# Eight identity products of 512 columns in the four routing stages of a gated cross-attention kernel

## The chip, the cores and the metric

The kernel runs on one core of a Trainium2 chip. The metric is the device time of one execution in microseconds. Engines are called by their names in the profile: PE is TensorE (matrix products), PEld its weight loads, DVE is VectorE, ACT ScalarE, POOL GpSimd, SP the engine that issues the DMAs here.

## The reference, cut to what matters

The input is 32 sequences of 64 tokens with 128 features. Four layers follow each other, each a cross-attention and a feed-forward part, added to `x` behind a gate of `tanh`:

```python
x = x + tanh(g_xattn[0]) * decayed_sum(layernorm(x), ctx)
x = x + tanh(g_ffn[0])   * moe16(layernorm(x))        # 16 experts and a shared one
x = x + tanh(g_xattn[1]) * attention(layernorm(x), ctx)
x = x + tanh(g_ffn[1])   * moe8(layernorm(x))         # top 2 of 8 experts
x = x + tanh(g_xattn[2]) * masked_attention(layernorm(x), ctx)
x = x + tanh(g_ffn[2])   * moe4_lora(layernorm(x))
x = x + tanh(g_xattn[3]) * perceiver(ctx, layernorm(x))
x = x + tanh(g_ffn[3])   * attention_and_moe8(layernorm(x))
```

The change stands in the second feed-forward part, `moe8`: for each token the two best of eight experts are chosen and weighted, and each expert runs on the tokens that chose it.

## The kernel before

**Tiling and stages.** The 2048 tokens are cut into four blocks of 512 (`BLOCKS` = 4), each of four tiles of 128 rows. All matrices are float32. The kernel has three phases. Phase a takes each block through `ffn0` (first expert layer), `attention` and `route1`; phase b, `experts1`, runs the eight experts of `moe8` on all tokens at once; phase c takes each block through the rest. So `route1` runs four times, about 90 us apart, at 113, 206, 298 and 390 us. They are called stages 1 to 4 here.

**What route1 does.** It turns the normed rows (line 388), computes the router's scores (line 1136), and VectorE finds each token's two best experts (lines 1188 to 1199) and signals `chosen_ready`. TensorE then counts, with two products of 32 columns, how many earlier tokens chose the same expert (lines 1142 and 1143, signal `ranked`). VectorE turns the ranks into one-hot marks of row and column (lines 1203 to 1214, signal `marks_ready`), and eight products of 128 columns (line 1150) place each token's number in a table. In the meantime VectorE computes the weights (1219 to 1223); TensorE turns them (1155) and multiplies them with a bias (1159), and VectorE adds that to `x` at line 1231, which ends the stage (`route_done`). The next block's `ffn0` begins with line 388 behind that signal, then the router at 937 and the shared expert at 950 and 951.

**What is woven in.** With a next block (`more`, stages 1 to 3) its opening runs inside the stage. TensorE turns its context (741), sums it over time (781), makes the keys (439, called through `context_a.keys`) and the values (455, called through `first_values`). VectorE opens its rows in steps (`next_block`): three ahead of the router, two (lines 328 and 812) between `chosen_ready` and the wait for `ranked`, and the rest after the weights; line 815 of that rest ends in `x_done`, for which `first_values(pe, 0)` waits. In stage 4 there is none of this.

**Order.** Every engine executes its own list in the order written; engines meet at semaphores only. `keep_clock(pe, bank, n, columns=512)` issues `n` products of the identity with the first columns of a weight into a bank that nobody reads, with no wait and no signal. The kernel calls it in other places already, in the attention for example (line 593). Each product of 512 columns appears as two records in the profile. Bank 1 held the turned rows of the second pair and is free when the router's scores are done.

Of the kernel before, what the change touches and what calls it, by code (L numbers as in the profile page):

```python
# [139 lines left out]
def build(nc, args, out):  # L140
    ctx = ExitStack()
    with ctx:
# [65 lines left out]
        banks = [ctx.enter_context(nc.psum_tensor(f"bank{i}", [P, 512], F32)) for i in range(8)]  # L208
# [34 lines left out]
        def due(sem, n):  # L243

            per_block, phase = total[sem.num]
            return n + now[phase] * per_block if per_block else n

        def ahead(sem, n):

            per_block, phase = total[sem.num]  # L250
            return n + (now[phase] + 1) * per_block

        def wait_for(engine, signal):
            sem, value, *after_routing = signal
            engine.wait_ge(sem, since_routing(sem, value) if after_routing else due(sem, value))
# [120 lines left out]
        def keep_clock(pe, bank, n, columns=512):  # L376


            for _ in range(n):
                pe.matmul(bank[:, 0:columns], ident, w_x1[:, 0:columns], start=True, stop=True)  # L380

        def turn_pair(pe, flow, turn, rows, pair, bank):
            if turn == 0:
                pe.wait_ge(flow.opened, due(flow.opened, 1))
            else:
                pe.wait_ge(flow.ready, due(flow.ready, 2 * turn + pair - 1))
            for t in pair_tiles(pair):
                m = pe.transpose(bank[:, (t % 2) * P:(t % 2 + 1) * P], rows[:, t, :], ident)  # L388
            m.then_inc(flow.turned, 1)
# [5 lines left out]
        def rows_taken(pe, flow, turn, pair=1):  # L395
            pe.wait_ge(flow.taken, due(flow.taken, 2 * turn + pair + 1))
# [382 lines left out]
        def sum_over_time(pe):  # L779
            pe.wait_ge(squared, ahead(squared, 1))  # L780
            pe.matmul(banks[2][:, :], k_const["decay"], decaying, start=True, stop=True).then_inc(summed, 1)

        def first_values(pe, half):
            if half == 0:
                pe.wait_ge(x_done, ahead(x_done, 1))
            else:
                pe.wait_ge(kv1.k_ready, ahead(kv1.k_ready, 1))
            kv1.values(pe, half, banks[2 + half])
# [301 lines left out]
        def route1(i, prev, turn_no):  # L1090
# [18 lines left out]
            def body(block, routed, half_ready, sig_ready, comb_ready, combT_done, combT_ready, bias_done, chosen_ready,  # L1109
                     ranked, marks_ready, placed, route_done):  # L1110
                @block.sync
                def _(sp):
                    sp.wait_ge(flow_a.opened, due(flow_a.opened, 1))
                    sp.wait_ge(context_a.turned, due(context_a.turned, 1))
                    if more:
                        load_rows(sp, i + 1)
                        load_context(sp, context_a, i + 1)
                    else:
                        load_context(sp, context_c, 0)
                        load_masks(sp, 0)  # L1120
                    sp.wait_ge(flow_a.ready, due(flow_a.ready, 4))
                    sp.dma_start(rows1_dram[1 + TOK * i:1 + TOK * i + TOK, :].rearrange("(t p) d -> p t d", p=P),
                                 xn[:, :, :]).then_inc(rows1_stored, 16)

                @block.tensor
                def _(pe):
                    wait_for(pe, prev.bank0)
                    wait_for(pe, prev.all_used)
                    for pair in range(2):
                        turn_pair(pe, flow_a, turn_no, xn, pair, banks[pair])  # L1130
                    if more:
                        context_a.turn(pe, banks[3])
                        sum_over_time(pe)
                    rows_taken(pe, flow_a, turn_no)
                    for t in range(TILES):
                        m = pe.matmul(banks[6][:, t * 8:(t + 1) * 8], xnT[:, t * P:(t + 1) * P], k_f1["wr"],
                                      start=True, stop=True)
                    m.then_inc(routed, 1)
                    if more:
                        context_a.keys(pe, banks[3])  # L1140
                    pe.wait_ge(chosen_ready, due(chosen_ready, 1))
                    pe.matmul(banks[7][:, 0:32], k_const["tri"], chosen, start=True, stop=False)
                    pe.matmul(banks[7][:, 0:32], ones[:, :], counts[:, 0:TILES, :], start=False,
                              stop=True).then_inc(ranked, 1)
                    if more:
                        first_values(pe, 0)
                        first_values(pe, 1)
                    pe.wait_ge(marks_ready, due(marks_ready, 1))
                    for n in range(2 * TILES):
                        m = pe.matmul(banks[5][:, 0:P], at_column[:, n, :], at_low[:, n, :], start=(n == 0),  # L1150
                                      stop=(n == 2 * TILES - 1))
                    m.then_inc(placed, 1)
                    pe.wait_ge(comb_ready, due(comb_ready, 1))
                    for t in range(TILES):
                        m = pe.transpose(banks[4][0:8, t * P:(t + 1) * P], comb[:, t, :], ident)
                    m.then_inc(combT_done, 1)
                    pe.wait_ge(combT_ready, due(combT_ready, 1))
                    for t in range(TILES):
                        m = pe.matmul(banks[0][:, t * D:(t + 1) * D], combT[:, t * P:(t + 1) * P], w_f1b[:, :],
                                      start=True, stop=True)  # L1160
                    m.then_inc(bias_done, 1)
# [1428 lines left out]
```

## Time and profile before

| | us |
|---|---|
| median of 3 runs | 1443.62 (1441.52 to 1445.06) |
| the profiled execution | 1443.03 |
| its span in the profile | 1441.2 |
| PE busy | 1184.6 (82%) |
| DVE busy | 959.6 (67%) |
| ACT busy | 684.3 (47%) |
| POOL busy | 356.5 (25%) |
| mean granted clock of TensorE | 0.927 of full speed |

The times of the profile are microseconds from the start of the span. A share of busy time is a mean over stages with different limits; what counts in one stage is which work ends last there. The granted clock is the share of TensorE's full 2.4 GHz that was let through: 0.50 is 1.2 GHz.

### The profile page before, as it was taken

To read this page: it belongs to the slowest core of one execution; us is meant where nothing else is said; L and a number is where in the kernel's file an instruction comes from. 1 tells how busy PE (TensorE), PEld (TensorE's weight loads), DVE (VectorE), ACT (ScalarE), POOL (GpSimd) and SP (SyncE) were. 2 spreads that over 40 slices of the span, in tenths; PEclk is the share of its full clock that TensorE was granted. 3 is DMA by queue.
4 is the path that set the end of the run, shared out by engine and by line. 5 is a ranking of instruction groups with operands and counts; after the bars stand their busy time and mean duration, and the time that the engine had idled before them with its cause. 6 is when DMAs were issued, how large, how long until landed. Compare 5 with 4: busy or idle time off the path is not lost.

```text
span 1441.2 us, 27259 instructions
## 1 busy us (share of the span) xinstructions
PE 1184.6 (82%) x10141; PEld 804.5 (56%) x10141; DVE 959.6 (67%) x2818; ACT 684.3 (47%) x1477; POOL 356.5 (25%) x307
## 2 busy tenths in 40 slices
PE   6885977859667872789979988979988979989987
PEld 4554645546457772345656545756545746446655
DVE  3466475674744544678776868776778776878774
ACT  3351432514425542257744467644457644457642
POOL 1211311213033443015320016330016330026200
PEclk9895987969959886899999999999999999999999
DMA  9000000000024441000010000010000010000000
GB/s 337 15 2 22 2 8 15 2 18 1 8 74 126 113 102 36 1 1 2 2 26 1 1 1 1 2 34 1 2 1 1 2 34 1 9 1 2 2 1 9
DMA packets 32628, 36.63 MB, mean 25 GB/s; under 512 B 4977, under 2 KB 24954, under 8 KB 32110
## 3 DMA queue, kind: packets, MB, share of 16 engines
q1 hardware_dynamic: 30226, 30.16, 6.8%
q0 software_dynamic: 2272, 4.72, 1.5%
q8 instruction: 83, 1.36, 0.4%
q14 instruction: 47, 0.39, 0.1%
HBM read 30.14 MB, written 4.73 MB: 24 GB/s over the span
## 4 chain that ended last, share of the span: by engine, by line
PE 45%; DVE 27%; issue 13%; POOL 6%; ACT 4%; DMA 1%; DVEq 0%; POOLq 0%; ACTq 0%
PE bank L1790 4%; PE bank L1795 4%; PE bank L1582 4%; DVE work L672 3%; DVE small L671 3%; PE bank L948 3%; PE bank L2214 3%; DVE small L678 2%; POOL q_more L1426 2%; PE bank L1783 2%; PE bank L519 2%; PE bank L1826 2%; PE bank L2199 2%; DVE small L2050 2%; PE bank L527 1%
## 5 line engine op out<-in xcount | busy, mean ns | idle before, releaser
L303 POOL TENSOR_TENSOR root<-variance,minus_half 128x2 f32<-128x2 f32 (+1 forms) x68 | 53.7, 789 | 655.9 <-DVE variance L320 413.8
L2023 POOL TENSOR_TENSOR small<-small 128x16 f32<-128x16 f32 x32 | 92.9, 2902 | 106.5 <-DVE small L2051 104.9
L1965 ACT ACTIVATE work<-work,small 128x128 f32<-128x128 f32 x256 | 78.3, 388 | 84.8 <-DVE small L2092 84.8
L393 ACT COPY xnT<-bank 128x256 f32<-128x256 f32 x56 | 20.4, 371 | 143.7 <-PE bank L388 143.6
L2050 DVE TENSOR_REDUCE small<-work 128x16 f32<-128x1024 f32 x48 | 58.4, 1217 | 42.2 <-ACT work L1929 40.6
L671 DVE TENSOR_REDUCE small<-bank 128x8 f32<-128x512 f32 x96 | 65.7, 684 | 24.4 <-PE bank L527 23.5
L1023 POOL TENSOR_TENSOR work<-work,small 128x256 f32<-128x256 f32 x64 | 46.2, 721 | 139.6 <-ACT work L997 139.6
L1795 PEld LDWEIGHTS bank<-consts,work 128*128 128x128 f32 x576 | 64.3, 141 | 29.1 <-issue 16.8
L637 ACT ACTIVATE work<-work 128x512 f32<-128x512 f32 x96 | 60.2, 630 | 40.9 <-DVE work L672 37.9
L1795 PE MATMUL bank<-consts,work 128*128 128x128 f32 x576 | 74.8, 275 | 5.2 <-DVE work L2064 2.3
L1790 PE MATMUL bank<-w_x,cxT 128*128 128x512 f32 x128 | 62.0, 606 | 17.1 <-DVE work L2064 17.1
L970 PEld LDWEIGHTS bank<-w_l,work 128*128 128x128 f32 x352 | 50.2, 190 | 39.4 <-ACT work L1004 34.8
L542 PE MATMUL bank<-consts,work 128*128 128x128 f32 x384 | 58.3, 283 | 16.3 <-ACT work L637 14.5
L2214 PEld LDWEIGHTS bank<-w_f,work 128*128 128x128 f32 x512 | 60.7, 192 | 17.9 <-issue 12.2
L542 PEld LDWEIGHTS bank<-consts,work 128*128 128x128 f32 x384 | 40.6, 141 | 53.0 <-ACT work L637 39.1
L672 DVE TENSOR_TENSOR work<-bank,small 128x512 f32<-128x512 f32 x96 | 66.4, 692 | 3.3
L2214 PE MATMUL bank<-w_f,work 128*128 128x128 f32 x512 | 62.5, 276 | 6.2 <-DVE xn L2296 5.8
L1051 DVE TENSOR_TENSOR work<-bank,work 128x256 f32<-128x256 f32 x64 | 27.2, 425 | 59.5 <-POOL work L1023 59.5
L644 ACT COPY work<-bank 128x512 f32<-128x512 f32 x96 | 54.0, 586 | 24.7 <-PE bank L542 23.4
L948 PE MATMUL bank<-w_l,xnT 128*128 128x512 f32 x128 | 65.5, 594 | 0.0
L1783 PE MATMUL bank<-w_x,cxT 128*128 128x512 f32 x128 | 63.2, 615 | 0.0
L2258 ACT ACTIVATE work<-bank 128x512 f32<-128x512 f32 x64 | 37.0, 600 | 49.2 <-PE bank L2199 47.5
(340 smaller groups left out, 2944.9 us busy)
## 6 DMA issues: line engine op xcount, KB each, us to landing
work<-in_up_dram SPq DMA_DIRECT2D x39, 258.0 KB, 2.9
y<-work SPq DMA_DIRECT2D x9, 264.0 KB, 3.1
w_f<-in_f_dram SPq DMA_DIRECT2D x1, 2180.0 KB
w_l<-in_l_dram SPq DMA_DIRECT2D x1, 2088.5 KB, 11.0
work<-in_ctx_dram SPq DMA_DIRECT2D x8, 256.0 KB, 3.3
w_f1d<-in_f1d_dram SPq DMA_DIRECT2D x4, 512.0 KB, 7.1
w_x<-in_x_dram SPq DMA_DIRECT2D x1, 2048.0 KB
work<-in_x_dram SPq DMA_DIRECT2D x4, 256.0 KB, 3.0
```

Source lines behind the costliest of these rows:

```text
L542: m = pe.transpose(banks[4 + half][:, (c % 4) * P:(c % 4 + 1) * P], p_sb[t % 2][:, c * P:(c + 1) * P], ident)
L637: act.activation(p_sb[t % 2][:, own], s_sb[t % 2][:, own], ACT.Exp).then_inc(p_ready, 1)
L671: link(dve.tensor_reduce(mx[:, t, hs], s, AX, ALU.max))
L672: ins = dve.tensor_tensor(d, s, mx[:, t, hs].unsqueeze(2).to_broadcast([P, 8, SEQ]), ALU.subtract)
L948: m = pe.matmul(a[:, :], xt, k_l0["gu"][:, g * 512:(g + 1) * 512], start=True, stop=True)
L1783: pe.matmul(banks[2 + j][:, :], cxT[:, b, :, :], k_x3["wkv"][:, 1024 + 512 * j:1536 + 512 * j], start=True, stop=True).then_inc(v_done, 1)
L1790: pe.matmul(banks[j][:, :], cxT[:, b, :, :], half_of(k_x3["wkv"], j), start=True, stop=True).then_inc(k_done, 1)
L1795: m = pe.transpose(bank[:, (c % 4) * P:(c % 4 + 1) * P], rows[:, c * P:(c + 1) * P], ident)
L1965: ins = act.activation(s_sb[b % 2][:, c * P:(c + 1) * P], s_sb[b % 2][:, c * P:(c + 1) * P], ACT.Exp, bias=negmax[b % 2][:, c:c + 1])
L2023: pool.tensor_tensor(k_rs, k_ssq, half_power, ALU.pow).then_inc(k_rooted, 1)
L2050: link(dve.tensor_reduce(dst, sq.rearrange("p (h d) -> p h d", d=XD), AX, ALU.add))
L2214: m = pe.matmul(y_of(e)[:, t, :], gT[2 * e + c][:, t * P:(t + 1) * P], k_f3["w2"][:, (2 * e + c) * D:(2 * e + c + 1) * D], start=(c == 0), ...
```

## The change

Two lines are added to TensorE's part of `route1`. Ahead of the wait for the chosen experts stand three products, ahead of the wait for the one-hot marks five. They are issued in each of the four stages, outside the two `if more` branches.

```diff
                     if more:
                         context_a.keys(pe, banks[3])
+                    keep_clock(pe, banks[1], 3)
                     pe.wait_ge(chosen_ready, due(chosen_ready, 1))
                     pe.matmul(banks[7][:, 0:32], k_const["tri"], chosen, start=True, stop=False)
...
                     if more:
                         first_values(pe, 0)
                         first_values(pe, 1)
+                    keep_clock(pe, banks[1], 5)
                     pe.wait_ge(marks_ready, due(marks_ready, 1))
                     for n in range(2 * TILES):
                         m = pe.matmul(banks[5][:, 0:P], at_column[:, n, :], at_low[:, n, :], start=(n == 0),
```

## Rows read from the trace of the kernel before

**Rows 1.** The page: the chain that ended last, by engine.
```profile
PE 45%; DVE 27%; issue 13%; POOL 6%; ACT 4%; DMA 1%; DVEq 0%; POOLq 0%; ACTq 0%
```
**Rows 2.** Chain of work, stage 1: start, us, engine, tile, line.
```profile
121.96 0.76 DVE work L812
122.75 0.23 DVE small L1203
...
128.70 0.61 DVE x_all L815
...
129.41 3.68 PE bank L455 x32
...
138.50 0.70 DVE x_all L1231
```
**Rows 3.** Timeline, PE, stage 1: start, us, line, out<-in, count, [idle before <-releaser].
```profile
112.86 0.69 PE L388 MATMUL bank<-consts,xn 128*128 128x128 f32 x2 [2.73 <-DVEq L339]
...
117.47 2.06 PE L439 MATMUL bank<-cT,w_x 128*128 128x512 f32 x2
120.77 0.64 PE L1142 MATMUL bank<-small,consts 128*128 128x32 f32 x2 [1.25 <-DVEq L1200]
121.22 0.61 PE L1143 MATMUL bank<-counts,ones 128*128 128x32 f32 x2
129.41 3.68 PE L455 MATMUL bank<-w_x,cT 128*64 128x128 f32 x32 [7.57 <-DVEq L816]
133.02 3.11 PE L1150 MATMUL bank<-work 128*128 128x128 f32 x16
135.97 0.60 PE L1155 MATMUL bank<-consts,small 128*8 128x128 f32 x4
...
140.91 1.86 PE L937 MATMUL bank<-w_l,xnT 128*128 128x17 f32 x8 [0.55 <-ACT xnT L393]
```
**Rows 4.** Timeline, PE, stage 2.
```profile
226.09 2.67 PE L1150 MATMUL bank<-work 128*128 128x128 f32 x16
228.60 0.60 PE L1155 MATMUL bank<-consts,small 128*8 128x128 f32 x4
```
**Rows 5.** Timeline, PE, stage 4.
```profile
390.79 1.46 PE L1136 MATMUL bank<-w_f,xnT 128*128 128x8 f32 x8 [0.46 <-ACT xnT L393]
395.40 0.64 PE L1142 MATMUL bank<-small,consts 128*128 128x32 f32 x2 [3.15 <-DVEq L1200]
...
401.46 3.69 PE L1150 MATMUL bank<-work 128*128 128x128 f32 x16 [5.00 <-DVE work L1214]
```
**Rows 6.** Windows: stretch, length, PE busy (records), granted clock, DMA share, GB/s.
```profile
111.38:135.27 23.89, 13.58 (x64) 0.50 0.07 19
129.41:135.27 5.86, 5.86 (x42) 0.50 0.11 32
206.95:227.43 20.48, 11.66 (x58) 0.50 0.05 14
222.48:227.43 4.95, 4.95 (x38) 0.50 0.02 5
295.70:319.59 23.89, 12.48 (x59) 0.50 0.04 12
314.83:319.59 4.76, 4.76 (x37) 0.50 0.00 0
391.27:404.92 13.65, 5.50 (x26) 0.50 0.03 9
```
**Rows 7.** Timeline, PE, at the lower clock, then at the upper.
```profile
114.20 1.91 PE L781 MATMUL bank<-work,consts 128*128 128x512 f32 x2
115.91 1.71 PE L1136 MATMUL bank<-w_f,xnT 128*128 128x8 f32 x8
...
150.56 1.02 PE L948 MATMUL bank<-w_l,xnT 128*128 128x512 f32 x2
151.42 0.60 PE L970 MATMUL bank<-w_l,work 128*128 128x128 f32 x4
151.86 0.38 PE L959 MATMUL bank<-consts,work 128*128 128x128 f32 x2
```
**Rows 8.** Timeline, DVE, the opening of the stage after stage 1.
```profile
145.92 0.58 DVE L1054 SCALAR_TENSOR_TENSOR work<-bank,small,work 128x352 f32<-128x352 f32 x1 [0.54 <-ACT work L997]
```

## The prediction, made before the changed kernel ran

> **What bounds the kernel now.** I read the chain of work that ended last first [rows 1]: TensorE has 45% of it and VectorE 27%, so no engine is the bound alone, and a change has to be priced in the stage in which it stands. Then I followed the chain through the first of the four routing stages [rows 2]. It runs through VectorE, from the opening of the next block (line 812) through the ranks (1203) to the new rows (815), then goes over to TensorE at the value products (455), and comes back to VectorE at line 1231. The chain doesn't pass through the two waits as such: it passes through what VectorE does meanwhile, and from line 455 on through what TensorE issues. That decides the case, so the next view is TensorE's order of time in that stage [rows 3].
>
> It has three gaps in it. The first is the 1.25 us before line 1142, the wait for the chosen experts. After line 1143 comes the second, 7.57 us, and the reader should see at which line it ends: not at line 1150, where the wait for the marks stands, but at line 455, where `first_values` waits for the new rows. VectorE writes the last mark before line 815 begins, so the marks are long there when the values are through, and line 1150 follows line 455 with no idle time. So in stages 1 to 3, where `more` is true, TensorE has **no wait for the marks**. Only stage 4, which has no next block, has one: 5.00 us before line 1150, and 3.15 us before line 1142 [rows 5].
>
> Last the granted clock [rows 6]: it was at its lower level, 1.2 GHz (0.50), from 111.38 to 135.27, and in the other three stages in the same place. In stage 1 it came back 5.86 us after the first value product, in stages 2 and 3 4.95 and 4.76 us after it, with TensorE busy all that time; mean 5.2 us.
>
> **What one product costs.** A product of 512 columns issues every 1.71 us at the lower level (line 781 at 114.20, line 1136 at 115.91) and every 0.86 us at the upper one (line 948 at 150.56, line 970 at 151.42) [rows 7]. A matmul of 128 columns takes 0.22 us at the upper level: line 970's two, from 151.42 to 151.86. So three products cost 2.58 to 5.13 us and five 4.30 to 8.55 us. Nothing is removed or moved, no wait is added, and no DMA or other engine's instruction; only TensorE's queue gets longer, and what stands behind the products in it waits.
>
> **First three products, stages 1 to 3.** The keys product (line 439) starts at 117.47 and issues for 1.71 us, so the group starts at 119.18. At the lower level it ends at 124.31, the two rank products take 1.06 us more (120.77 to 121.83 in the row), and VectorE gets the ranks at 125.4, where it took them at 122.75: 2.7 us late. At the upper level they are there at 122.3, before VectorE has done line 812, and nothing is lost. Between these I let the clock rise 5.2 us after the keys product starts, at 122.67. I don't count from the transposes at 112.86 (line 388 in the rows), because TensorE went on from there without a gap to the end of the keys product and the clock had not come back. Then 3.49 us of the group are at 1.71 us each (2.04 products), the rest is 0.96 x 0.86 = 0.83 us, the group ends at 123.50, the rank products at half their time (an estimate) at 124.03: **1.3 us late**. VectorE does the marks, the weights and line 815 in order behind this [rows 2], so the whole of it reaches line 455: 3 x 1.3 = 4.0 us, bounds 0 and 8.1.
>
> **Five products, stages 1 to 3.** They stand between line 455 and line 1150, in no wait, on the chain. The values issue for 3.61 us (129.41 to 133.02); if the clock rises 5.2 us after they start, 1.59 us of the five are at the lower level (0.93 product) and 4.07 x 0.86 = 3.50 us follow: 5.09 us. They give something back: the eight marks products took 2.95 us in stage 1 [rows 3] and 2.51 us in stage 2 [rows 4], with stage 3 counted as stage 2; at the upper level they take 8 x 0.22 = 1.76 us, so 0.90 us less in the mean. Net **4.2 us a stage**, 12.6 in all. The bounds are 4.30 - 0.90 = 3.4 us a stage at the upper level throughout, and 8.55 + 3.69 - 2.66 = 9.6 us at the lower one (3.69 from [rows 5]). VectorE is no cover: it waits at lines 1227 and 1231 for just these products.
>
> **The opening of the next stage.** If the clock stays up longer, the shared-expert layers at its start gain. In stage 1 the router products (line 937) took 1.86 us, up to 0.9 of which can go, and VectorE's first gate waited 0.54 us for ScalarE, which waits for TensorE there [rows 8]; its own top-two work is just before that. So at most 1.4 us after stage 1 and, with the router there already faster, some 0.5 after each of stages 2 and 3: 0 to 2.4 us, and I take 1.0, as the short waits of this part brought the clock down before.
>
> **Stage 4.** Here the products do stand in waits. The three start at 392.25 (line 1136's end) and, with the clock low for 5.2 us, end at 397.38, where the chosen experts came at 395.40: 1.98 us late, less 0.53 at the rank products, 1.45. The five then take 4.30 us, up to 402.2, and the marks come at 401.46 + 1.45 = 402.9: hidden. The marks products go from 3.69 us to some 1.8 (1.76 of issue), so 1.8 back. Net -0.3; bounds -2.3 (group in time, all at the upper level) and +5.5 (all at the lower: 1.98, and 3.5 for the five, which end at 407.0 against 403.4).
>
> **The sum.** 4.0 + 12.6 - 0.3 - 1.0 = +15.3 us. The profiled execution took 1443.03 us (its span is 1441.2), 0.6 below the median of the runs shown, 1443.62; 1443.0 + 15.3 = 1458.3, say **1458.5 us**, 1.0% slower.
>
> **A rule against the rows.** The four stretches at the lower level last 23.89, 20.48, 23.89 and 13.65 us, and TensorE was busy in 13.58, 11.66, 12.48 and 5.50 us of them, 43.2 in all [rows 6]. The Trainium skill ("TensorE: Matmul & The Clock Gate", Terms) puts the penalty at the throttled time times one minus the clock's share. By it the 81.9 us would cost 41 us, and with all of that gone the time would be 1402. This trace doesn't agree, as in almost half of that time TensorE did nothing that a clock could shorten; by the rows the sum stays at +15.3.
>
> **Rivals.** (1) *The clock never rises in the products.* All terms at their lower-level ends: 8.1 + 3 x 9.6 + 5.5 = 42.4 us, so 1485. For it: the clock was low for 20 us and more with TensorE over half busy. Against it: it rose after 4.8 to 5.9 us of value products, and here the products double that length.
> (2) *The other side, not slower: the first group holds the clock.* Place: the 7.57 us wait for line 815's rows. If the clock is up by the first three products and doesn't fall in that wait, the values lose half of 3.61 us, 1.8, the marks 0.9, the opening 0.8 a stage, against 4.3 for the five and nothing for the group: 0.8 x 3 = 2.4, and -2.3 in stage 4, together 0: 1443. It decides from the point where the ranks come before 122.75 and the first value product is at the upper level. Against it: the fall at 111.38 came in a gap of 2.73 us before line 388 [rows 3, 6], and this one stays over 5 us long.
> (3) *Faster: the low clock is what these stages pay for.* If all that TensorE does in the four low stretches ran at the upper level and lay on the chain, half of the 43.2 us [rows 6] would go, 21.6: 1421. Against it: much of that work (lines 388 to 439) stands ahead of the products, and five of them, at least 4.3 us a stage, are on the chain themselves. The Trainium skill's page named above states the same rule, on the throttled time instead of the busy one.
> (4) *The change doesn't do what it says.* In stages 1 to 3 the five are not in a wait; that is in the forecast.
>
> **How the numbers follow.** The forecast has 0.80, rival 1 0.09, rival 2 0.08, rival 3 0.03. The forecast's own range goes from its terms at the upper level (0 + 10.2 - 2.4 - 2.3 = +5.5, 1448.5) to a first group at the lower one with a late rise in the second (8.1 + 3 x 4.6 + 0.2 = +22, 1465), and I add 5 us above for stages that differ: 1448 to 1470. Rivals 1 and 3 and most of rival 2 are left out. A measurement of this kernel tells 0.3%, 4.3 us, from no change. Faster by more than that: rival 3 and a little, 0.04; within it: most of rival 2 and the low edge of the forecast, 0.10; slower: 0.86.
>
> **What would show it.** In the profile after: five products of lines 376 to 380 directly behind line 455 and directly ahead of line 1150, with no idle time on either side, in stages 1 to 3; line 1203 about 1.3 us later against line 812's end, with VectorE waiting for line 1143; the marks products at some 1.8 us; lines 815 to 1231 some 4 us longer; and stage 4's length about the same. The prediction is wrong if the values run at the upper level, if line 1203 still follows line 812 at once, or if the openings of the next stages shrink by over 2 us each.

## The result and the profile after

The changed kernel takes **1462.28 us** (1460.53 to 1463.32) where the kernel before took 1442.59 beside it (the median of four runs): a ratio of 1.0133, 95% interval 1.0115 to 1.0151, so 19.7 us slower. The prediction was 1458.5 us in a range of 1448 to 1470; the time lies inside it, 3.8 us above the forecast.

The page of the kernel after: TensorE's busy time, and the chain by engine ([rows 1] before).

```profile
span 1461.0 us, 27387 instructions
...
PE 1217.0 (83%) x10205; PEld 818.6 (56%) x10205; DVE 958.7 (66%) x2818; ACT 684.5 (47%) x1477; POOL 356.5 (24%) x307
...
PE 46%; DVE 26%; issue 13%; POOL 6%; ACT 4%; DMA 1%; DVEq 0%; POOLq 0%; ACTq 0%
```

VectorE does exactly what it did, 958.7 us against 959.6, and TensorE is 32 us longer busy. The mean granted clock went up, from 0.927 to 0.934, while the time went up too: a better clock alone says nothing of the time.

TensorE's timeline of stage 1 after, answering to [rows 3]. The code's lines have moved by one or two (1142 is 1143 now, 1150 is 1152), and the products show the line inside `keep_clock`, 380.

```profile
113.36 0.69 PE L388 MATMUL bank<-consts,xn 128*128 128x128 f32 x2 [2.73 <-DVEq L339]
...
117.97 2.05 PE L439 MATMUL bank<-cT,w_x 128*128 128x512 f32 x2
119.81 3.98 PE L380 MATMUL bank<-w_x,consts 128*128 128x512 f32 x6
123.63 0.30 PE L1143 MATMUL bank<-small,consts 128*128 128x32 f32 x2
123.77 0.39 PE L1144 MATMUL bank<-counts,ones 128*128 128x32 f32 x2
130.91 3.68 PE L455 MATMUL bank<-w_x,cT 128*64 128x128 f32 x32 [6.76 <-DVEq L816]
134.53 5.25 PE L380 MATMUL bank<-w_x,consts 128*128 128x512 f32 x10
139.61 1.95 PE L1152 MATMUL bank<-work 128*128 128x128 f32 x16
141.40 0.60 PE L1157 MATMUL bank<-consts,small 128*8 128x128 f32 x4
...
144.67 0.66 PE L388 MATMUL bank<-consts,xn_next 128*128 128x128 f32 x4 [0.86 <-DVE x_all L1233]
145.94 1.64 PE L937 MATMUL bank<-w_l,xnT 128*128 128x17 f32 x8 [0.61 <-ACT xnT L393]
```

The reader should see three things. The wait in front of line 1143 is gone, but what stands there now outlasts it. The long wait is still in front of line 455 (6.76 us). And the five products run between lines 455 and 1152 with no idle time on either side, so all of them are added to the chain. VectorE's timeline shows the first of these from its side: it now waits 1.07 us for the ranks, which it took at once before ([rows 2], line 1203).

```profile
122.45 0.75 DVE L812 SCALAR_TENSOR_TENSOR work<-bank,tg,xn_next 128x512 f32<-128x512 f32 x1
124.27 0.22 DVE L1205 TENSOR_TENSOR small<-small,bank 128x64 f32<-128x64 f32 x1 [1.07 <-PE bank L1144]
```

The windows of the kernel after, answering to [rows 6] (stretch, length, PE busy, granted clock, DMA share, GB/s):

```profile
112.06:122.30 10.24, 8.94 (x21) 0.50 0.09 26
122.30:129.12 6.82, 1.86 (x8) 1.00 0.00 0
129.12:135.95 6.83, 5.04 (x34) 0.50 0.01 3
135.95:146.19 10.24, 8.11 (x44) 1.00 0.16 49
146.19:153.02 6.83, 6.83 (x20) 0.50 0.01 4
245.18:252.00 6.82, 6.82 (x20) 0.50 0.00 0
344.16:350.99 6.83, 6.83 (x19) 0.50 0.01 2
```

The first group raised the clock at 122.30. In the wait for the new rows it fell again, at 129.12, before the values began, and inside the five it rose at 135.95. The last three rows are the surprise: after each of stages 1 to 3 the clock fell to the lower level for 6.8 us, just behind the start of line 937, so nearly the whole opening of the next `ffn0` ran at 1.2 GHz.

From the starts of these lines in both profiles, in us, for stages 1, 2, 3:

| | before | after | sum of differences |
|---|---|---|---|
| line 388 (second pair) to 455 | 16.55, 16.07, 16.54 | 17.55, 17.53, 17.37 | +3.3 |
| line 455 to 1155 (1157) | 6.56, 6.12, 6.04 | 10.49, 10.47, 10.38 | +12.6 |
| 1155 (1157) to the next 388 | 3.28, 3.28, 3.27 | 3.27, 3.27, 3.28 | 0 |
| opening: 388 to the first 948 | 7.70, 6.62, 6.63 | 8.22, 8.23, 8.28 | +3.8 |
| stage 4: 388 to the next stage's first transposes | 18.38 | 17.62 | -0.8 |

That is +18.9 us of the 19.8 by which the spans differ; 0.5 of the rest is that stage 1 itself began later. This start moved between 110.5 and 114.0 us from profile to profile, so below only the lengths of stages are compared.

The first row of the table holds 0.46 us that is not the ranks. Before, the clock fell in stage 2 only at 206.95, behind line 388 at 206.41, so that the transposes at its start ran at the upper level; after, it fell ahead of them, as in the other stages. VectorE's own waits for the ranks were 1.07, 1.04 and 0.89 us, where before it took them 0.03 to 0.04 us behind line 812: 2.9 us late in sum.

### The profile page after: what moved, and what is told of

The parts are those of the page before. It is cut to its first block, busy times and chain, and to the rows that moved or that the text cites. A ratio compares the mean times of both kernels' runs of the same rounds, so it can differ in the third digit from the quotient of the medians.

```text
span 1461.0 us, 27387 instructions
## 1 busy us (share of the span) xinstructions
PE 1217.0 (83%) x10205; PEld 818.6 (56%) x10205; DVE 958.7 (66%) x2818; ACT 684.5 (47%) x1477; POOL 356.5 (24%) x307
## 4 chain that ended last, share of the span: by engine, by line
PE 46%; DVE 26%; issue 13%; POOL 6%; ACT 4%; DMA 1%; DVEq 0%; POOLq 0%; ACTq 0%
PE bank L1792 4%; PE bank L1797 4%; PE bank L1584 4%; DVE work L672 3%; DVE small L671 3%; PE bank L948 3%; PE bank L2216 3%; DVE small L678 3%; PE bank L380 2%; POOL q_more L1428 2%; PE bank L1785 2%; PE bank L519 2%; PE bank L1828 2%; PE bank L2201 2%; DVE small L2052 2%
## 5 line engine op out<-in xcount | busy, mean ns | idle before, releaser
L380 PE MATMUL bank<-w_x,consts 128*128 128x512 f32 (+1 forms) x112 | 59.8, 655 | 2.6 <-ACT xnT L1921 2.6
```

## The experiments

Theory A is that of the prediction: a product costs what it adds on the chain at its own place. Theory B is the blunt rival: the 32 products cost the same wherever they stand, 19.7 / 32 = 0.6 us each.

**Three alone.** The second group is taken out.

```diff
-                    keep_clock(pe, banks[1], 5)
```

> Only the three products ahead of the wait for the chosen experts, in all four stages. Theory A (each group costs what it adds on the chain where it stands): the ranks come 0.8 to 1.5 us late in stages 1 to 3 as in the changed kernel (3.3 us in sum), about 1.5 us late in stage 4 with nothing given back there as the clock falls again in the wait for the marks, the openings of the next stages as before within 1 us each: +4 to +6 us over the kernel before. Theory B (the 32 products cost the same 0.6 us each wherever they stand): 12 of them, +7.4 us.

Measured: 1443.55 us, ratio 1.0008 (0.9997 to 1.0018), no change that can be told, +0.6 us. Both numbers missed, B's by more. VectorE waited 0.96, 0.58 and 0.57 us for the ranks, and line 388 to 455 took 17.48, 17.08 and 16.55 us: 2.0 us in sum, not 3.3, as the clock was up earlier in the group (3.4 to 4.1 us after the keys product started, 4.0 to 4.3 in the changed kernel). In stage 3 the late ranks don't show in the length, because the transposes at its start ran at the upper level. From line 455 to the transposes of the weights 0.75 us came back, and the openings took 6.6 us each, 1.1 less in sum than in the profile of before. Stage 4 grew to 20.68 us, 2.3 more than before. This profile is of the slowest of the ten runs, 1446.23 us, 2.7 above their median; whether the others paid as much in stage 4 is not shown. Its rows show where it went: three products took 5.26 us to their end at the lower clock, and the marks products afterwards ran at 3.8 us all the same.

```profile
393.47 5.47 PE L380 MATMUL bank<-w_x,consts 128*128 128x512 f32 x6
398.73 0.47 PE L1143 MATMUL bank<-small,consts 128*128 128x32 f32 x2
...
404.51 3.78 PE L1151 MATMUL bank<-work 128*128 128x128 f32 x16 [5.00 <-DVE work L1215]
```

**Five alone.** The first group is taken out.

```diff
-                    keep_clock(pe, banks[1], 3)
```

> Only the five products ahead of the wait for the marks, in all four stages. Theory A: they stand behind the value products in stages 1 to 3, 12.6 us net of the shorter marks products; the openings 3.8 us longer as in the changed kernel, if the clock falls at the same point of them; stage 4 between -1 and +2 as the clock rises only inside the five: +15 to +18 us over the kernel before. Theory B: 20 products, +12.3 us.

Measured: 1456.66 us, ratio 1.0099 (1.0078 to 1.0120), +13.7. The stages are 4.3, 4.3 and 4.7 us longer, 13.3 in sum; the openings took 6.75, 8.28 and 6.82, only 0.9 more than before in sum. So the five are two thirds of the loss and more, and the loss in the openings isn't tied to their number: the same five gave 6.8 us in two openings and 8.3 in the third. The profile is of the fastest of the four runs, 1454.26 us. The total fits B as well as A; the runs that follow separate them. Alone the two groups cost 0.6 and 13.7 us, 14.3 together, and in one kernel 19.7: of the 5.4 us between, 4.0 are in the openings of the profiles (-1.1 and +0.9 alone, +3.8 together).

**Stage 4 alone.** Both groups only where both stand in waits.

```diff
-                    keep_clock(pe, banks[1], 3)
+                    keep_clock(pe, banks[1], 0 if more else 3)
...
-                    keep_clock(pe, banks[1], 5)
+                    keep_clock(pe, banks[1], 0 if more else 5)
```

> Both groups in stage 4 alone, where both stand in real waits; stages 1 to 3 as before. Theory A: -1.0 us against the kernel before, the stage from line 1136 to the first product behind it 16.5 us long as in the changed kernel, 17.5 before. Theory B: 8 products, +4.9 us.

Measured: 1441.46 us, ratio 0.9989 (0.9979 to 0.9999), -1.5. B falls, with its +4.9. But A's reason isn't borne out either: the stage from line 1136 took 17.78 us, not 16.5 (17.47 before), as the clock rose later in the first group and the ranks came later. VectorE waited 2.73 us for the ranks there, 1.44 in the changed kernel and 1.21 before. What these eight products bring in stage 4 lies within 1 us of nothing in the five kernels that have them (17.62 to 19.20 us from line 388, 18.38 before). So the 1.5 us of this total are not shown to come from stage 4. Stages 1 to 3 are here those of the kernel before, and their openings took 6.62 us each: the 7.70 us after stage 1 in the profile of before does not come in every execution, so sums of three openings can be compared to about 1 us only.

**Ten in place of five.**

```diff
-                    keep_clock(pe, banks[1], 5)
+                    keep_clock(pe, banks[1], 10)
```

> Ten products in place of the five, the three kept. Theory A: 15 more products in stages 1 to 3 at 0.86 us each on the chain, 12.9 us, and in stage 4 some 3.7 us behind the marks, so +36 us over the kernel before; the openings change with the point at which the clock falls. Theory B: 52 products, +32 us. If the five had been hidden in part, less than 0.86 us would be seen for each product from line 455 to line 1157.

Measured: 1475.71 us, ratio 1.0222 (1.0205 to 1.0239), 13.4 us above the changed kernel's time. The timeline of stage 1:

```profile
129.94 3.68 PE L455 MATMUL bank<-w_x,cT 128*64 128x128 f32 x32 [6.77 <-DVEq L816]
133.55 9.52 PE L380 MATMUL bank<-w_x,consts 128*128 128x512 f32 x20
142.91 1.95 PE L1152 MATMUL bank<-work 128*128 128x128 f32 x16
```

From line 455 to the marks it is now 12.97 us against 8.70: five more products cost 4.27 us, 0.854 each, the whole issue time at the upper level ([rows 7]). Nothing of them is hidden. The openings were 7.9 us each. The total, +32.7 against the kernel before, is nearer to B's 32 than to A's 36: 13.4 us came where A had 16.6. In the two profiles the three stages are 12.0 us longer and the openings 1.0 shorter. It is the price of one product at this place, not the total, that speaks for A here. Stage 4 paid 4.8 us more, where 3.7 were expected.

**The five ahead of the values.** Same number, one step earlier, in the wait that exists.

```diff
+                    keep_clock(pe, banks[1], 5)
                     if more:
                         first_values(pe, 0)
                         first_values(pe, 1)
-                    keep_clock(pe, banks[1], 5)
```

> The changed kernel with the five products one step earlier: ahead of the value products, in the wait for the new rows, and not behind them. Theory A (the place decides, not the number): five take 4.3 us at the upper level of the 6.8 us in which TensorE waits there, so they are hidden; the ranks stay about 1 us late; the values fall from 3.61 to some 1.8 us and the marks products stay at 1.8, so line 388 to line 1157 takes 1 to 2 us a stage less than before the change, the openings within 1.6 us: 3 to 8 us faster than the kernel before. Theory C (the clock falls again in the 2 us that are left of the wait): values 3.6 us, no gain there, about +2 us. Theory B (each product costs 0.6 us wherever it stands): +19 us.

Measured: 1441.22 us, ratio 0.9998 (0.9989 to 1.0008): no change against the kernel before, and some 20 us less than the changed kernel for moving one line. That settles place against number. The gain over the kernel before that A expected didn't come, for two reasons that the profile shows. The openings took 8.25, 8.25 and 7.70 us, 3.3 more than before in sum. And in stage 3 the clock fell again while the values ran, so that these and the marks products took 2.4 and 3.0 us where stages 1 and 2 had 1.9 and 1.9 (the first row holds the last five of the group's ten records):

```profile
309.72 2.31 PE L380 MATMUL bank<-w_x,consts 128*128 128x512 f32 x5
314.43 2.49 PE L455 MATMUL bank<-w_x,cT 128*64 128x128 f32 x32 [2.40 <-DVEq L816]
316.85 3.13 PE L1152 MATMUL bank<-work 128*128 128x128 f32 x16
```

The idle time left in front of line 455 was 2.4 us in all three stages; in stage 3 the clock fell 1.3 us after the values had begun, in the other two it was up until the opening.

**The five ahead of the values, without the three** (in stages 1 to 3; stage 4 as in the changed kernel).

```diff
-                    keep_clock(pe, banks[1], 3)
+                    keep_clock(pe, banks[1], 0 if more else 3)
...
+                    keep_clock(pe, banks[1], 5)
                     if more:
                         first_values(pe, 0)
                         first_values(pe, 1)
-                    keep_clock(pe, banks[1], 5)
```

> Without the three in stages 1 to 3, and the five ahead of the value products; stage 4 as in the changed kernel. Theory A: the ranks come when they came before (line 388 to line 455 at 16.1 to 16.6 us), the five begin at the lower level and take 5 to 7 us of the 7.57 us wait; values and marks some 1 to 2.7 us a stage shorter, depending on how early the clock rises: 2 to 9 us faster than the kernel before. If the five don't raise the clock before the values start, no change.

Measured: 1436.18 us, ratio 0.9966 (0.9951 to 0.9980), 5.0 us faster than before. Line 388 to 455 is at 16.54 us again, so the three were the whole of the late ranks; values and marks take 1.9 us each, and the stages 23.6 us instead of 25.5 to 26.4. The openings took 8.03, 6.62 and 8.28, so some of it was lost there again.

**Products in the short waits.** The changed kernel, with two more products where the stage ends.

```diff
                     m.then_inc(combT_done, 1)
+                    keep_clock(pe, banks[1], 1 if more else 0, 256)
                     pe.wait_ge(combT_ready, due(combT_ready, 1))
...
                     m.then_inc(bias_done, 1)
+                    keep_clock(pe, banks[1], 1 if more else 0)
```

> The changed kernel with one product of 256 columns behind line 1157 and one of 512 behind line 1161, in the two short waits before the next stage opens (0.67 and 0.86 us), stages 1 to 3. Theory A (the openings are 0.5 to 1.7 us longer in the changed kernel because the clock falls in those short waits, just as the router's products start): the clock stays at the upper level into the opening, which takes at most 6.6 us from line 388 to line 948 instead of 8.2: 4 to 7 us faster than the changed kernel. Rival D (VectorE's top-two work sets the opening): openings as they are, no change.

Measured: 1453.51 us (1449.78 to 1458.12), ratio to the kernel before 1.0093 (1.0063 to 1.0123) against the changed kernel's 1.0133; with the kernel before at 1441.19 in this group of runs that is +12.3 us where the changed kernel has +19.7. The openings fell from 8.2 to 5.93, 5.86 and 5.86 us, 7.1 us in sum, and the clock stayed up through all three; the windows show the first:

```profile
127.70:134.50 6.80, 4.88 (x34) 0.50 0.00 0
134.50:152.00 17.50, 15.85 (x78) 1.00 0.11 31
```

So the low clock is what makes the openings long, which shows the cause of the one term that the prediction had with the wrong sign. The 24 openings of the eight kernels without these two products agree: where the clock was down for 3.41 us they took 6.61 to 6.82 us (11 of them), where it was down for 6.83 us 7.70 to 8.28 (13). Rival D sets at most the floor: at the upper level TensorE waits 0.81 us for VectorE's first gate there. The profile is of one of the two shorter runs, 1450.90 us; the other two took 1456 and 1458, and what their openings took is not shown.

```profile
147.30 0.76 PE L951 MATMUL bank<-w_l,xnT 128*128 128x352 f32 x2
148.86 0.55 PE L959 MATMUL bank<-consts,work 128*128 128x128 f32 x3 [0.81 <-DVE work L1054]
```

**Each wait filled to its size.** One product ahead of the chosen experts (two in stage 4), six ahead of the values (five ahead of the marks in stage 4), and the two in the short waits.

```diff
-                    keep_clock(pe, banks[1], 3)
+                    keep_clock(pe, banks[1], 1 if more else 2)
...
+                    keep_clock(pe, banks[1], 6 if more else 5)
                     if more:
                         first_values(pe, 0)
                         first_values(pe, 1)
-                    keep_clock(pe, banks[1], 5)
...
+                    keep_clock(pe, banks[1], 1 if more else 0, 256)
...
+                    keep_clock(pe, banks[1], 1 if more else 0)
```

> One product ahead of the wait for the chosen experts in stages 1 to 3 and two in stage 4, six ahead of the value products in stages 1 to 3 (five ahead of the marks in stage 4), and the two products in the short waits. Theory A: no late ranks, values and marks 1 to 2.7 us a stage shorter, openings 6.0 to 6.6 us, stage 4 about 1 us shorter: 5 to 13 us faster than the kernel before. Theory B: 33 products, +20 us.

Measured: **1430.21 us** (1428.80 to 1432.24), ratio 0.9922 (0.9904 to 0.9940): 11 us faster than the kernel before, and the fastest of all. It issues 34 products against the changed kernel's 32, three of them of 256 columns (the expectation counted 33). TensorE's timeline of stage 1, then the windows of the same stretch:

```profile
117.49 2.06 PE L439 MATMUL bank<-cT,w_x 128*128 128x512 f32 x2
119.33 1.91 PE L380 MATMUL bank<-w_x,consts 128*128 128x512 f32 x2
121.04 0.47 PE L1143 MATMUL bank<-small,consts 128*128 128x32 f32 x2
121.33 0.53 PE L1144 MATMUL bank<-counts,ones 128*128 128x32 f32 x2
121.69 5.40 PE L380 MATMUL bank<-w_x,consts 128*128 128x512 f32 x12
129.41 1.97 PE L455 MATMUL bank<-w_x,cT 128*64 128x128 f32 x32 [2.32 <-DVEq L816]
131.30 2.05 PE L1152 MATMUL bank<-work 128*128 128x128 f32 x16
...
137.74 1.04 PE L937 MATMUL bank<-w_l,xnT 128*128 128x17 f32 x8 [0.61 <-ACT xnT L393]
```
```profile
111.40:121.60 10.20, 8.72 (x24) 0.50 0.09 26
121.60:143.40 21.80, 17.84 (x104) 1.00 0.08 25
```

The ranks are in time (388 to 455 is 16.53 us), the values and marks run at the upper level, and the clock stays there to the end of the opening. The three stages took 23.6 us each, the openings 5.9, and stage 4, with two products in its first wait, 16.89: 6.8, 3.3 and 1.5 us less than before, 11.6 together.

## Why the prediction was right, and where it was not

**The place of the five: right.** That there is no wait for the marks in stages 1 to 3 was read from the row in which the long wait ends, and it is two thirds of the result: 4.2 us a stage were forecast net of the shorter marks products, 3.9, 4.35 and 4.3 were measured, 12.6 in sum both times. The clock rose 5.0, 5.0 and 4.8 us after the values started, where 5.2 was taken. Ten products showed the price of 0.854 us each, and moving the five ahead of the values took nearly all of the loss away.

**The three: right in kind, somewhat too dear.** 1.3 us late in each stage were forecast; VectorE's waits show 1.0, 1.0 and 0.85, 2.9 in place of 4.0. Line 388 to 455 grew by 3.3, with the 0.46 us of stage 2's transposes in it. The clock rose 4.3, 4.3 and 4.0 us after the keys product started, where 5.2 was taken.

**The openings: wrong, with the wrong sign.** The step that failed is the term "I take 1.0" of gain. In its place stand 3.8 us of loss against the profile of before, and 4.9 against the openings of the run with stage 4 alone. The prediction looked only at how much a higher clock could save and priced the fall as if it stayed where it was. It moved: before, in stage 2, the clock fell about 1.1 us after the router's products (line 937) had started and was back 3.4 us later; after the change it fell 0.15 to 0.25 us after their start and was down for 6.8 us, over the shared-expert layers too. The short-wait run shows that this clock was the cause of the longer openings; why the fall moved stays open. The size of the term wasn't to be had from the rows of before: openings of 6.6 to 8.3 us occur in the kernels that add nothing in the short waits, with the fall at different moments, and the uncertainty should have reached above nothing as well as below.

**Stage 4: small, as forecast, though not for a steady reason.** -0.3 was forecast and -0.8 measured in the one profile. With the same eight products other kernels had 18.5 to 19.2 us there, against 18.38 before. Three products are one too many for a wait of 3.15 us at the lower clock; two gave 16.89.

**The sum.** 15.3 was forecast, 19.7 came; the opening's 4.8 us is more than the whole difference. Against it go 0.7 us that the first row of the table gives less than 4.0 and 0.5 in stage 4; the 0.9 us that the table does not hold add to it. That the time lies so near the forecast is owed in part to these opposite signs.

**The rivals.** Rival 1 (the clock never rises) fell: the clock rose inside both groups in stages 1 to 3, and inside the first in stage 4. Rival 2 had its condition set out rightly, ranks by the old time and values at the upper level, and the changed kernel met neither half of it. With the products inside the wait the filled kernel meets both, and is faster. Rival 3 fell for this change. The low stretches of the four stages went from 81.9 us to 37.6 in the filled kernel (10.24 in each of stages 1 to 3, 6.83 in stage 4), and those of the openings to nothing; the time fell by 11.0 us. The Trainium skill's rule of the penalty ("TensorE: Matmul & The Clock Gate", Terms) would put 22 us (an estimate) on the 44.4 us of the stages alone. The runs show less, as before the change TensorE was busy in only 43.2 of the 81.9 us ([rows 6]). The same page of the Trainium skill, in its section "Why this matters for your kernels", advises against long idle gaps between bursts of matmuls; the filled kernel agrees, with the values at 1.9 us in place of 3.6.

## What to carry to other kernels

Before an engine is given filler work "in a wait", read in its timeline at which instruction the wait really ends. Here TensorE waited at line 455, and the five written behind it lay on the chain with their whole price, while with the same five ahead of it the time was that of the kernel before. Size the filler by its price at the lower clock and by the wait that is there, short waits included, and look one stage further: the clock that falls after the last filler can cost the next stage as much as the filler gave (3.3 us against 2.9 with the five ahead of the values). A term that depends on when the clock falls has a range on both sides.

## What was not expected of the hardware

The same 2.4 us of idle time ahead of line 455 went with a fall of the clock in one stage and with none in two others, in one execution. A fall just as the router's products began lasted 6.8 us in all three openings of the changed kernel, although TensorE was busy for every bit of it, where before two falls that came with line 950 lasted 3.4 us.

```profile
138.68:145.51 6.83, 5.71 (x17) 0.50 0.00 1
234.26:237.67 3.41, 3.41 (x7) 0.50 0.00 0
326.42:329.83 3.41, 3.41 (x7) 0.50 0.00 0
```

These are the windows of the kernel before. The second and third are to be held against 245.18 and 344.16 of the kernel after, above: busy throughout, half as long. The first shows that the long kind is not new: after stage 1 the clock fell before the opening had begun, and this opening took 7.70 us. In all 24 openings without products in the short waits, a fall ahead of the start of line 937, or up to 0.45 us behind it, lasted 6.83 us, and one from 0.53 us behind it on lasted 3.41. Why the one kind lasted twice as long as the other was not tried.
